# The order of work within a pipelined turn of a decoder kernel: dense products placed between light ones

## The diff under test

The order of the pieces within a turn is changed on TensorE, and on VectorE, ScalarE and GpSimd to match. The second half of the retention gate (r_g 1) moves from in front of the decay scores to between the two halves of the retention output, which r_out now computes in two calls. The key product of the context (x_k) moves from the end of the turn to in front of the retention output, and its result goes to a bank of the r ring in place of the x ring. The first value product (x_v 0) moves from the start of the next turn into the place that x_k had. The two value projections of retention and x_q stand earlier, the router's first layer (z_r1) later, and the probability transposes are cut into pairs with score products and other pieces between. x_out waits for its low-part operand only in front of its second half. The prologue for the first sequence follows the new order. What is computed is the same. The diff, cut to its core (the prologues of VectorE and ScalarE, and the one-line edits of r_z, r_sq and of semaphore counts, are left out):

```diff
-R_ITEMS = (["dve"] * 4 + ["dve"] * 2 + ["act"] * 2 + ["dve"] + ["dve"] * 8 + ["dve"] * 3 + ["act"]
-           + [None] + ["dve"] * 2)
-(R_XT, R_QK, R_G, R_QT, R_KT, R_V, R_S, R_O, R_VAR, R_GT, R_RB) = (
-    0, 1, (3, 8), 4, 5, (6, 7), (9, 10, 11, 12, 13, 14, 15, 16), 17, 19, 20, 22)
+R_ITEMS = (["dve"] * 4 + ["act"] + ["dve"] * 2 + ["act"] + ["dve"] * 8 + ["dve"] * 5 + ["act"] + ["dve"] * 2)
+(R_XT, R_QK, R_G, R_V, R_QT, R_KT, R_S, R_NK, R_O, R_VAR, R_GT, R_RB) = (
+    0, 1, (3, 18), (4, 7), 5, 6, (8, 9, 10, 11, 12, 13, 14, 15), 16, (17, 19), 20, 21, 22)
 R_TRIOS = ((0, 1, 2), (3, 4, 5), (6, 7))
 X_ITEMS = (["dve"] * 3 + ["act"] * 5 + ["act", "dve"] * 2 + ["act"] * 4 + ["act", "dve"] * 2
-           + ["act", "act", "dve", "dve", "dve", "act"])
-(X_Y, X_T2, X_Q, X_S, X_V1, X_P, X_RS, X_U, X_RB, X_NK, X_O, X_NV) = (
-    0, 1, 2, ((4, 5, 6, 7), (12, 13, 14, 15)), 3, (8, 16), 20, 21, 22, 23, 24, 25)
+           + ["act", "act", "dve", None, "act", "dve"])
+(X_Y, X_T2, X_Q, X_S, X_V1, X_P, X_RS, X_U, X_RB, X_NV, X_O) = (
+    0, 1, 2, ((4, 5, 6, 7), (12, 13, 14, 15)), 3, (8, 16), 20, 21, 22, 24, 25)
 Z_ITEMS = ["act", "act", "dve", "dve"]
...
-            def r_out(b):
-                pe.wait_ge(*r_read(b, R_V[1]))
-                for n in range(2):
-                    pe.wait_ge(*r_read(b, R_S[4 * n + 3]))
-                    pe.wait_ge(*r_free(b, R_O + n))
-                    for j in range(2):
-                        for half in range(2):
-                            h = 2 * (2 * n + j) + half
-                            o = rbank(R_O + n)[DV * half:DV * (half + 1), j * T:(j + 1) * T]
-                            mm(o, vc[:, 0, h * DV:(h + 1) * DV], R[:, h, 0:T], True, False)
-                            last = mm(o[:, P:T], vc[:, 1, h * DV:(h + 1) * DV], R[:, h, T:SC], False, True)
-                    filled("r", last)
+            def r_out(b, n):
+                if n == 0:
+                    pe.wait_ge(*r_read(b, R_V[1]))
+                pe.wait_ge(*r_read(b, R_S[4 * n + 3]))
+                pe.wait_ge(*r_free(b, R_O[n]))
+                for j in range(2):
+                    for half in range(2):
+                        h = 2 * (2 * n + j) + half
+                        o = rbank(R_O[n])[DV * half:DV * (half + 1), j * T:(j + 1) * T]
+                        mm(o, vc[:, 0, h * DV:(h + 1) * DV], R[:, h, 0:T], True, False)
+                        last = mm(o[:, P:T], vc[:, 1, h * DV:(h + 1) * DV], R[:, h, T:SC], False, True)
+                filled("r", last)
...
             def x_k(b):
 
                 pe.wait_ge(ctx_lo, b + 1)
-                pe.wait_ge(*x_free(b - 1, X_NK))
+                pe.wait_ge(*r_free(b, R_NK))
                 for g in range(KD):
-                    last = product(xbank(X_NK)[:, g * T:(g + 1) * T], KC,
+                    last = product(rbank(R_NK)[:, g * T:(g + 1) * T], KC,
                                    lambda k, a: w_s[:, a, k, g * P:(g + 1) * P], lambda k, a: ctx_sb[a][:, k, :])
-                filled("x", last)
+                filled("r", last)
...
                 if t == 0:
-                    pe.wait_ge(uT_lo, b + 1)
                     pe.wait_ge(*x_free(b, X_O))
                 o = xbank(X_O)[:, t * D:(t + 1) * D]
-                last = product(o, 2 * KD, lambda k, a: (t2T if k < KD else uT)[:, a, k % KD, t * P:(t + 1) * P],
-                               lambda k, a: w_o[:, a, k, :])
+                for k in range(2 * KD):
+                    if t == 0 and k == KD:
+                        pe.wait_ge(uT_lo, b + 1)
+                    for n, (a, w) in enumerate(PAIRS):
+                        last = mm(o, (t2T if k < KD else uT)[:, a, k % KD, t * P:(t + 1) * P], w_o[:, w, k, :],
+                                  k == 0 and n == 0, k == 2 * KD - 1 and n == 2)
...
                 j, k = i - 1, i - 2
                 if r: r_xt(i)
-                if x: x_v(j, 0)
                 if x: x_y(j)
                 if z: z_t3(k)
                 if r: r_qk(i)
-                if z: z_r1(k, 0)
-                if x: x_t2(j)
-                if z: z_r1(k, 1)
                 if r: r_g(i, 0, 0)
                 if r: r_g(i, 0, 1)
-                if x: x_q(j)
-                if r: r_qkt(i)
-                if x: x_v(j, 1)
+                if x: x_t2(j)
                 if r: r_v(i, 0, 0)
                 if r: r_v(i, 0, 1)
+                if x: x_q(j)
+                if x: x_v(j, 1)
+                if r: r_qkt(i)
                 if x: x_scores(j, 0)
                 if r: r_v(i, 1, 0)
                 if r: r_v(i, 1, 1)
+                if z: z_r1(k, 0)
+                if z: z_r1(k, 1)
+                if r: r_scores(i, R_TRIOS[0])
+                if x: x_probs(j, 0, 0)
+                if x: x_probs(j, 0, 1)
+                if r: r_scores(i, R_TRIOS[1])
+                if x: x_probs(j, 0, 2)
+                if x: x_probs(j, 0, 3)
+                if r: r_scores(i, R_TRIOS[2])
+                if x: x_scores(j, 1)
+                if r: x_k(i)
+                if r: r_out(i, 0)
+                if z: z_lg(k)
                 if r: r_g(i, 1, 0)
                 if r: r_g(i, 1, 1)
-                if z: z_lg(k)
-                if r: r_scores(i, R_TRIOS[0])
-                for h in range(4):
-                    if x: x_probs(j, 0, h)
+                if x: x_probs(j, 1, 0)
+                if x: x_probs(j, 1, 1)
+                if r: r_out(i, 1)
+                if x: x_probs(j, 1, 2)
+                if x: x_probs(j, 1, 3)
                 if z: z_rank(k)
-                if r: r_scores(i, R_TRIOS[1])
-                if x: x_scores(j, 1)
-                if r: r_scores(i, R_TRIOS[2])
-                if r: r_out(i)
-                for h in range(4):
-                    if x: x_probs(j, 1, h)
                 if r: r_var(i)
                 if x: x_u(j)
                 if x: x_rb(j)
-                if r: x_k(i)
+                if r: x_v(i, 0)
                 elif x: pe.drain().then_inc(x_filled, 1)
+                if r: r_gt(i)
                 if x: x_out(j, 0)
-                if r: r_gt(i)
+                if r: r_rb(i)
                 if x: x_out(j, 1)
-                if r: r_rb(i)
 
 
             pe.wait_ge(ld["ident"], 16)
-            pe.sem_inc(x_filled, X_NK)
+            pe.sem_inc(x_filled, number(X_ITEMS, X_NV) - 1)
             r_xt(0)
             pe.wait_ge(const_lo, C_QK)
             r_qk(0)
             pe.wait_ge(const_lo, C_G)
             r_g(0, 0, 0)
             r_g(0, 0, 1)
+            pe.wait_ge(const_lo, C_V)
+            r_v(0, 0, 0)
+            r_v(0, 0, 1)
             r_qkt(0)
-            pe.wait_ge(const_lo, C_V)
-            for t in range(TPB):
-                for half in range(KD):
-                    r_v(0, t, half)
+            r_v(0, 1, 0)
+            r_v(0, 1, 1)
+            for trio in R_TRIOS:
+                r_scores(0, trio)
+            pe.wait_ge(const_lo, C_S)
+            x_k(0)
+            r_out(0, 0)
             r_g(0, 1, 0)
             r_g(0, 1, 1)
-            for trio in R_TRIOS:
-                r_scores(0, trio)
-            r_out(0)
+            r_out(0, 1)
             pe.wait_ge(ld["const"], CONSTS * 16)
             r_var(0)
+            x_v(0, 0)
+            pe.drain().then_inc(x_filled, 1)
             r_gt(0)
-            pe.wait_ge(const_lo, C_S)
-            x_k(0)
-            pe.drain().then_inc(x_filled, 1)
             pe.wait_ge(sel_s, 2)
...
                 if r: r_low(i)
                 if x: x_x1(j)
+                if r: r_rotate(i, (0,))
+                if x: x_norm2(j)
+                if r: r_rotate(i, (1,))
+                if x: low_t2(j)
                 if z: z_sum(k)
-                if x: x_norm2(j)
-                if r: r_rotate(i, (0,))
-                if x: low_t2(j)
-                if r: r_rotate(i, (1,))
-                if z: z_r1(k)
+                if r: r_gate(i, 0)
                 if x: x_q(j)
-                if r: r_gate(i, 0)
                 if x: low_q(j)
                 if last: low_weights(0, 1)
                 if r: r_low_qk(i)
                 if x: x_max(j, 0, range(4))
                 if x: x_values(j)
+                if r: r_decay(i, R_TRIOS[0])
+                if x: x_probs(j, 0, 1)
+                if r: r_decay(i, R_TRIOS[1])
+                if x: x_probs(j, 0, 3)
+                if r: r_decay(i, R_TRIOS[2])
+                if x: x_max(j, 1, range(4))
+                if z: z_r1(k)
+                if r: x_k(i)
+                if more: r_norm1a(i + 1)
+                if z: z_route(k)
+                if r: r_z(i, 0)
                 if r: r_gate(i, 1)
-                if z: z_route(k)
-                if r: r_decay(i, R_TRIOS[0])
                 if z: z_pick(k)
-                if x: x_probs(j, 0, 1)
-                if x: x_probs(j, 0, 3)
-                if r: r_decay(i, R_TRIOS[1])
-                if x: x_max(j, 1, range(4))
-                if r: r_decay(i, R_TRIOS[2])
```

(93 more changed lines are left out.)

## The computation

```python
x = x + retention(layernorm(x), w_qkv, w_gated, w_proj, decay)
#   q, k rotated; out = ((q k^T) * scale * decay_mask) v; y = silu(h w_gated) * groupnorm(out) w_proj
x = x + cross(ctx, layernorm(x), mask, mask, W_src, b_src, W_tgt, b_tgt, W_out, b_out)
#   softmax(q k^T / sqrt(32), masked) v, then [tgt, update] W_out + b_out
x = x + experts(layernorm(x), rw1, rb1, rw2, rb2, ew1, eb1, ew2, eb2)
#   logits = silu(t rw1 + rb1) rw2 + rb2, top 2 of 8, softmax over them, weighted sum of expert outputs
```

## The kernel as it stood

| | |
|---|---|
| time, median of 3 | 1186.57 us (1185.77 to 1186.6) |
| the profiled execution | 1188.39 us, span 1186.6 us |
| TensorE (PE) busy in the span | 1030.6 us (87%), weight loads (PEld) 900.7 us |
| VectorE, ScalarE, GpSimd busy | 821.2 us, 541.8 us, 409.6 us |
| transposes of the rotated q and k begin, in turn 1 and in turn 7 | 77.05 us and 383.89 us |
| 90 to 180 us: PE busy, DVE busy, granted clock | 83.46 of 90 us, 61.86 us, 0.95 |
| 270 to 360 us: PE busy, DVE busy, granted clock | 80.53 of 90 us, 65.64 us, 0.96 |
| 360 to 450 us: PE busy, DVE busy, granted clock | 84.49 of 90 us, 60.88 us, 0.93 |
| 830 to 1187 us (second phase): PE busy, granted clock | 298.17 of 357 us, 0.91 |
| chain of work that ended last | PE 48%, DVE 24%, issue 11%, POOL 7%, ACT 6% |

### One profiled run, no edit

One profiled execution on the slowest core, in us unless ns is written; L12 is line 12 of the kernel. 1 busy time (PEld: TensorE's weight loads), 2 busy tenths in 40 slices (PEclk: granted clock), 3 DMA queues, 4 the chain that ended last, 5 costly groups with the idle time before them and its releaser, 6 DMA issues.

```text
span 1186.6 us, 29307 instructions
## 1 busy us (share of the span) xinstructions
PE 1030.6 (87%) x8496; PEld 900.7 (76%) x8497; DVE 821.2 (69%) x2271; ACT 541.8 (46%) x1368; POOL 409.6 (35%) x365
## 2 busy tenths in 40 slices
PE   4589898989989998998999989898654999999993
PEld 3478787878878887877888878787533888888883
DVE  6456767667676767767676676766677777777782
ACT  2234535344363544436354453534552555555551
POOL 1313243341424324242442424334111444444443
PEclk8699999989999899999989999998866999999997
DMA  5110101101010110101011010110742444444442
GB/s 184 63 32 1 41 28 43 45 18 40 18 40 27 49 40 18 40 27 34 32 41 40 18 40 27 44 36 20 272 164 82 74 74 72 74 72 72 75 73 31
DMA packets 45423, 65.79 MB, mean 55 GB/s; under 512 B 6960, under 2 KB 37696, under 8 KB 45008
## 3 DMA queue, kind: packets, MB, share of 16 engines
q1 hardware_dynamic: 31376, 46.90, 12.5%
q0 software_dynamic: 13440, 17.97, 9.2%
q10 hardware_dynamic: 576, 0.53, 0.1%
HBM read 41.90 MB, written 23.48 MB: 55 GB/s over the span
## 4 chain that ended last, share of the span: by engine, by line
PE 48%; DVE 24%; issue 11%; POOL 7%; ACT 6%; DMA 2%; DVEq 1%; POOLq 0%; SPq 0%
PE psum L536 40%; DVE R L1020 3%; ACT pr L1532 3%; POOL rstd L1722 3%; PE psum L899 3%; DVE nmx L1081 2%; PE psum L553 2%; DVE stats L963 2%; POOL rot_a L1727 2%; DVE pT L1093 2%; PE psum L880 2%; DVE xn L972 2%; DMA out<-yo,yi 1%; POOL veps L1720 1%; PE psum L718 1%
## 5 line engine op out<-in xcount | busy, mean ns | idle before, releaser
L1807 POOL DMA_INDIRECT out<-yo,yi x72 | 111.5, 1549 | 171.5 <-DVE yi L1420 100.1
L1532 ACT ACTIVATE pr<-psum,nmx 128x256 f32<-128x256 f32 x256 | 118.7, 487 | 70.9 <-DVE nmx L1081 70.9
L1743 POOL TENSOR_TENSOR ctx_l<-ctx_raw,ctx_h 128x1024 fp32r<-128x1024 f32 x16 | 38.0, 2374 | 252.7 <-ACT ctx_h L1518 229.6
L536 PE MATMUL psum<-w,xT 128*128 x432 | 120.3, 415 | 0.5 <-issue 0.5
L536 PE MATMUL psum<-w,hT 128*128 x864 | 120.2, 289 | 0.4 <-issue 0.4
L1081 DVE TENSOR_REDUCE nmx<-psum 128x2 f32<-128x512 f32 x128 | 79.5, 685 | 40.9 <-PE psum L536 40.9
L536 PEld LDWEIGHTS psum<-w,hT 128*128 128x128 f32 x864 | 106.9, 189 | 1.0 <-issue 0.8
L536 PEld LDWEIGHTS psum<-w,xT 128*128 128x128 f32 x432 | 77.5, 192 | 16.9 <-issue 2.1
L1766 POOL DMA_INDIRECT slot_in<-xn,posu x64 | 64.9, 1014 | 57.4 <-DVE posu L1197 40.3
L718 PE MATMUL psum<-ident,pr 128*128 128x128 f32 x512 | 79.9, 322 | 2.8 <-ACT pr L1532 2.8
L1720 POOL TENSOR_SCALAR veps<-mv 128x2 f32<-128x2 f32 x48 | 14.3, 297 | 184.7 <-DVE mv L967 179.3
(11 more groups left out here) (204 smaller groups left out, 2613.1 us busy)
## 6 DMA issues: line engine op xcount, KB each, us to landing
xt<-slot_in SPq DMA_DIRECT2D x72, 130.0 KB
ctx_raw<-in_ctxT SPq DMA_DIRECT2D x16, 512.0 KB, 3.3
w<-in_ew SPq DMA_DIRECT2D x16, 512.0 KB, 6.8
xa<-in_x SPq DMA_DIRECT2D x16, 256.0 KB, 3.7
out<-xc SPq DMA_DIRECT2D x16, 256.0 KB, 2.2
mrow<-in_maskrow SPq DMA_DIRECT2D x16, 128.0 KB, 3.6
bias<-in_eb SPq DMA_DIRECT2D x1, 2048.0 KB, 7.1
out<-yo,yi POOLq DMA_INDIRECT x72
```

Of the source, the lines that this page charges most:

```text
L536: return nc.tensor.matmul(o, l, r, start=first, stop=last)
L1532: ins = A.activation(pr[:, h, :], xbank(n)[:, g * T:(g + 1) * T], ACT.Exp, bias=nmx[:, t, h:h + 1], accum_out=rsum[:, t, h:h + 1])
L1743: G.tensor_tensor(ctx_l[:].rearrange("p c s -> p (c s)"), ctx_raw[:].rearrange("p c s -> p (c s)"), ctx_h[:].rearrange("p c s -> p (c s)") ...
L1807: G.indirect_dma_start(out[:, :], bass.IndirectOffsetOnAxis(ap=yi[:, k:k + 1], axis=0), yo[:, k, :], None, compute_op=ALU.add).then_inc(ad ...
```

## Measured

Change in run time: -1.5%.

The changed kernel takes 1168.74 us (median of 4, 1165.86 to 1171.69) against 1186.17 us (median of 4) before: ratio 0.9854, 95% interval 0.9826 to 0.9883, so 17.4 us less. Its four times lie in two pairs, 1165.86 and 1166.1 us at a mean granted clock of 0.959 and 0.956, and 1171.39 and 1171.69 us at 0.953 and 0.952. The profile is of the 1166.1 us execution, so the two traces differ by more than the medians: 1186.6 - 1164.3 = 22.3 us of span.

The account below looks back on a forecast made before the run. TensorE was taken to bound the first phase. Gains of 24 us over 15 turns and 2 us in the prologue gave 1186.6 - 26 = 1160.6 us, predicted as 1161 us, range 1135 to 1190 us.

Parts of the forecast that it names:

- TensorE sets the time, and its low clock costs 2 us a turn: First phase: TensorE, busy above 89%, sets the time; its clock at 0.50 after waits and light products costs 2 us a turn.
- Of 3.8 us of waits half goes, and 1.0 us comes back as small gaps: 0.9 us a turn: First-phase turn: TensorE's removed waits, 3.8 us, come back by half, gaining 1.9 us; small gaps added elsewhere take 1.0 us.
- The three waits meant: TensorE in 180 us, about 3.5 turns: second gate 6.2 us, decayed scores 4.3 us, rotation 3.0 us; 3.8 us a turn.
- the queries: New TensorE wait expected: only one value product and the transposes stand between the queries and their scores; no separate size.
- The feared wait for the value copy behind two exponentials: New wait expected at the third decay score, for a value copy behind two exponentials on ScalarE; no separate size.
- The clock gives back 0.7 of its 2 us: First-phase turn: 0.7 of the low clock's 2 us returns, as fewer idle gaps and light products stand together.
- 15 turns at 1.6 us, 24 us: First phase: 1.6 us gained a turn after waits, clock and added gaps, in 15 turns, 24 us.
- The prologue, 2 us: Prologue: key product fills part of the 8.20 us wait, some 3 us; VectorE's earlier context-weight split loses about as much; counted 2 us.
- The route to a slower kernel: Shorter distances to queries and value copy cost 2.5 us a turn, 1.5 us of waits goes, clock unchanged: 1202 us; slower 0.18.

## Review

### Why the prediction was right, and where it was not

The outcome was inside the forecast: 1161 us was given as likeliest, 1135 to 1190 us as the range, and 1168.74 us was measured. The gain is 17.4 us by the medians (1.5%) and 22.3 us between the two traces, where the forecast had 26 us (2.2%). The direction and the place of the gain were right; the sizes of its two parts came out near the forecast by sums that differ from it, and that is partly luck.

The main cause of the gain is that dense products now stand in the stretches in which TensorE had waited for VectorE or done only light work. With them a steady turn of the first phase fell from 51.2 to 49.5 us, and of these 1.71 us, 1.06 us is waiting of TensorE that is gone (17.25 us in four turns became 13.01 us) and 0.65 us is busy time, with the granted clock at 1.00 in place of 0.95. Neither half stands alone. With 12 dense matmuls added to the old order, where it waited for the gate, the clock was 1.00 in 9 of 14 turns and the kernel still took 1185.45 us, against 1186.48 us before. With the gate moved alone in the old order a turn at equal clock lost 0.6 us of length, more turns fell to 0.93 of the clock, and the kernel took 1189.57 us. And the new order needs its pieces together: with the gate alone put back it took 1194.23 us, with the key product and the first value product put back 1191.75 us, both above the time before, so the other moves alone do not carry the gain. Whether each of those others is needed (the earlier value projections, the later router layer, the transposes in pairs) was not tried.

Point by point:

- *TensorE sets the time, and its low clock costs 2 us a turn.* The first half is true of the turn as a whole, but not everywhere in it. In the old order VectorE set the pace between the decay scores and the retention output: a turn of TensorE at a clock of 0.90 was 2.70 us busier than one at 0.97, and only 0.90 us longer. As busy time the 2 us are about right (an estimate is below); as lost time, which is how the forecast took them, they are wrong in kind, since most of them lay under waits.
- *Of 3.8 us of waits half goes, and 1.0 us comes back as small gaps: 0.9 us a turn.* Measured 1.06 us, by another sum. The three waits meant were 13.5 us in four turns, so 3.4 us a turn; the forecast had divided them by 3.5 turns. The gate's wait (1.5 us) and the rotation's (0.75 us) went, that for the decayed scores fell from 1.1 to 0.55 us and that for the transposed probabilities, which was not named, from 0.6 to 0.15 us. So 3.3 us went and 2.1 us came in, more than half. What came in was not what was named, save the queries (0.4 us): the group norm's root 1.07 us, and 0.6 us more for the norms' rows (0.85 us in place of 0.3 us a turn). The feared wait for the value copy behind two exponentials is not there in a steady turn, because the router's first layer, moved there, covers it; where that layer is absent, in turn 1, it was 1.85 us.
- *The clock gives back 0.7 of its 2 us.* Busy time fell by 0.65 us, but by a different sum. The clock came back wholly, to 1.00. An estimate of what that gave: with the 12 matmuls added, a turn of the old order at 1.00 is busy 46.3 us, some 1.5 us of it their work, so the old order at full clock needs about 44.8 us. It was busy 46.9 us a turn with its low stretches, so the clock gave about 2 us; the new order at full clock is busy 46.2 us, so about 1.4 us of that is spent again. Some 0.4 us of these 1.4 us are the probability transposes, cut in pairs: 1.09 + 1.09 us and 1.04 + 1.09 us where one group of 16 takes 1.97 us. Where the other 1.0 us goes was not traced to single pieces. The retention output in two calls is not among them: in 10 of 14 turns of before a wait already cut it into two parts of 1.57 us.
- *15 turns at 1.6 us, 24 us.* This term was too large by its count: a steady turn gained 1.71 us, but the 14 intervals between turns 1 and 15 gave 20.0 us, since the first two gained nothing. The first holds the wait of 1.85 us for the value copy and 10 us of low clock, the second a wait of 2.00 us for norm rows and a low stretch of 3.4 us.
- *The prologue, 2 us.* Measured 2.7 us or 4.1 us, by where in turn 1 one counts. The key product now fills much of the group norm's wait, which fell from 8.20 to 2.49 us.
- The rest of the miss, from the profiled execution of 1166.1 us to the median of 1168.74 us, is that two of four executions took 5.5 us more, at a mean clock of 0.952 and 0.953 in place of 0.956 and 0.959. No profile was taken of one of these, so the turns that lost it are not known.
- The route to a slower kernel (new short distances cost 2.5 us a turn, the clock unchanged) did not happen. A slower kernel was near by another route: with either piece put back, a low stretch returned to most turns, and the kernel was above the time before.

What holds the clock up was tried in one place. In the old order the clock fell behind the wait of 1.5 us for the gate and the light work after it, and idle time and light work cannot be told apart there. With the gate put back in the new order they nearly can: in the turn looked at, the clock fell at about 360 us, behind nearly 9 us of retention output, transposes and 8-column products and one idle gap, which lasted 0.61 us. When 12 dense matmuls were put among these, the gap stayed, and the turns without a low stretch rose from 1 to 7 of the 12 behind the first two. So light work, and not only idle time, has a part in bringing it down. The gap may have one too: five turns still fell with it, and the changed kernel, which has no such gap there and has the dense gate product, kept 1.00 in all 12. The Trainium skill, in "TensorE: Matmul & The Clock Gate", "Part 4: PE-mode transpose", says that transposes do not count as busy in the way that other matmuls do. The light stretch here holds transposes among other light products, but no run took them alone, so none shows it.

Left open: what the full clock alone is worth in the old order (the added matmuls also stood ahead of the router's product, and so delayed VectorE's work behind it), and what the key product's move alone is worth there (in the kernel with that move alone VectorE and GpSimd got into each other's way, and it took 1283.43 us).

### What to carry to other kernels

Where two engines take turns at setting the pace, place dense TensorE work into the stretches in which the other engine is the slower one; then shorter waits and a clock that stays up help together, and either without the other may give nothing, as it did here. Price a low clock by comparing two turns of the same trace at different clocks, length against length, not by how much longer the matmuls take. Before an operation is moved on one engine, look at what runs on its neighbours at the new time.

### What the runs showed of the hardware

- The clock fell to half speed (1.2 GHz) behind a stretch of nearly 9 us in which TensorE was busy but for one gap of 0.61 us, with light products. A block of 12 dense matmuls among them kept it at 2.4 GHz in 7 of 12 turns, where without the block it was 1 of 12.
- A VectorE operation of two elements per partition took 2.14 us in place of 0.16 us while GpSimd ran a 2.36 us subtraction, and the next 1.09 us in place of 0.17 us. The Trainium skill, "GPSIMD Engine Reference", "8. Key points", says that the two share SBUF interfaces and get in each other's way when VectorE has two SBUF inputs or runs in a two-port mode. The trace agrees for the first, which has two SBUF inputs; whether the copy ran in such a mode no trace shows.
- The changed kernel has a mild form of it: the second norm's rows take 929 ns each in place of 410 ns, beside GpSimd's rotation sum. TensorE waits for these rows 0.58 us a turn, where it was 0.28 us.
